# Score matmuls of two neighbouring units alternate, into two banks

### What is the reference?

```python
q = split(einsum('btc,oc->bto', layernorm(x), wq) + bq) * SCALE      # 16 heads of 16
k, v = split(ctx @ wk.T + bk), split(ctx @ wv.T + bv)
scores = einsum('bhrd,bhcd->bhrc', q, k)                             # 128 x 128 per head
attn = softmax(where(c <= r, scores, -inf))
x = x + tanh(g_xattn) * (merge(attn @ v) @ wo.T + bo)
w, e = top_k(softmax(layernorm(x) @ gate_w.T), 2)
expert = silu(einsum('nh,edh->ned', layernorm(x), expert_w) + expert_b)
x = x + tanh(g_ffn) * (sum_j w_j * expert[e_j]) @ combine_w.T
```

### What does the change do?

`scores(p, m)` now makes two units, 2m and 2m + 1, in one run of 12 matmuls: each matmul of the one is followed by the same matmul of the other, which uses another 32-row group of the array and the other bank. It starts when the row maxima of all units before are done. The four calls stand where units 0, 2, 3 and 6 stood: the places of units 1, 4, 5 and 7 are gone, so that unit 1 no longer stands ahead of the output projection. VectorE takes the row maxima 0 and 1 together, before `accumulate(3)`, and 2 and 3 together after the residual; 4 and 5 come one place earlier. The negated scores have four buffers in place of two, so a row maximum waits for the exponentials of four units before.

```diff
-        neg_s = sb("neg_s", [P, 2, 4, P])
+        neg_s = sb("neg_s", [P, 4, 4, P])
...
-            def scores(p, u):
-
-                s, g = divmod(u, 4)
-                rows = slice(32 * g, 32 * g + 32)
-                bank = S[u % 2]
-                if u == 0:
+            def scores(p, m):
+
+                if m == 0:
                     pe.wait_ge(q_split, 2 * p + 2)
                     pe.wait_ge(k_split, p + 1)
-                wait(pe, max_ready, 8 * p + u - 1)
+                wait(pe, max_ready, 8 * p + 2 * m)
                 for a in range(KC):
                     for n, (l, r) in enumerate(((q_hi, k_hi), (q_lo, k_hi), (q_hi, k_lo))):
-                        last = mm(bank[:, a * 256:(a + 1) * 256], l[rows, a, s, :],
-                                  r[rows, a, s, :, :], start=n == 0, stop=n == 2)
-                last.then_inc(s_done, 1)
+                        for j in range(2):
+                            s, g = divmod(2 * m + j, 4)
+                            rows = slice(32 * g, 32 * g + 32)
+                            last = mm(S[j][:, a * 256:(a + 1) * 256], l[rows, a, s, :],
+                                      r[rows, a, s, :, :], start=n == 0, stop=n == 2)
+                            if a == KC - 1 and n == 2:
+                                last.then_inc(s_done, 1)
...
                     expert_unit(p4, 7)
-                if on[2]:
-                    scores(p2, 1)
                 if on[3]:
                     pe.wait_ge(oTl_ready, p3 + 1)
                     output_projection(p3)
                 if on[2]:
-                    scores(p2, 2)
+                    scores(p2, 1)
...
                     transposed_exp(p2, 0)
-                    scores(p2, 3)
-                    scores(p2, 4)
+                    scores(p2, 2)
...
-                    scores(p2, 5)
                     transposed_exp(p2, 2)
                     times_v(p2, 1)
-                    scores(p2, 6)
+                    scores(p2, 3)
                 if on[1]:
                     pe.wait_ge(xTl_ready, p1 + 1)
                     queries(p1)
                 if on[2]:
-                    scores(p2, 7)
                     transposed_exp(p2, 3)
...
-                wait_alone(dve, exp_ready, 8 * p + u - 1)
+                wait_alone(dve, exp_ready, 8 * p + u - 3)
                 for j in range(4):
-                    last = v.tensor_tensor_reduce(neg_s[:, u % 2, j, :], S[u % 2][:, j * P:(j + 1) * P], causal,
+                    last = v.tensor_tensor_reduce(neg_s[:, u % 4, j, :], S[u % 2][:, j * P:(j + 1) * P], causal,
...
                 if on[2]:
                     row_max(p2, 0)
+                    row_max(p2, 1)
                 if on[4]:
                     accumulate(p4, 3)
                 if on[3]:
                     add_residual(p3)
                 if on[2]:
-                    row_max(p2, 1)
                     row_max(p2, 2)
+                    row_max(p2, 3)
```

### What does the profiler show before the change?

How to read it: one execution, slowest core, us unless ns; L and a number is a source line. 1 busy time by engine, 2 the same in 40 slices (tenths; PEclk the granted TensorE clock), 3 DMA queues, 4 the chain that set the end, 5 groups by cost and what they waited for, 6 DMA issues and landing times.

```text
span 1320.4 us, 31753 instructions
## 1 busy us (share of the span) xinstructions
PE 1240.8 (94%) x9176; PEld 1057.5 (80%) x9270; DVE 1037.2 (79%) x3994; ACT 922.8 (70%) x2192; POOL 588.0 (45%) x968
## 2 busy tenths in 40 slices
PE   4899999999999999999999999999999999999986
PEld 3788888888888888888888887888888888888874
DVE  3668778878888878888878888778887888788773
ACT  3677667777777777777678777677776677767653
POOL 4544345544444545445444444454543454444410
PEclk9789899989999989999999999899998999899897
DMA  5100100100000000100110000000010001010000
GB/s 152 38 25 17 33 16 32 32 16 32 32 16 32 32 32 16 32 32 16 32 32 29 18 32 26 22 32 32 16 32 19 28 32 32 16 32 17 9 9 16
DMA packets 39789, 37.78 MB, mean 29 GB/s; under 512 B 3257, under 2 KB 39761, under 8 KB 39761
## 3 DMA queue, kind: packets, MB, share of 16 engines
q1 hardware_dynamic: 39760, 37.43, 9.0%
HBM read 29.02 MB, written 8.39 MB: 28 GB/s over the span
## 4 chain that ended last, share of the span: by engine, by line
PE 82%; issue 8%; DVE 6%; ACT 1%; DVEq 1%; POOL 1%; DMA 0%; SPq 0%; POOLq 0%; ACTq 0%
PE bank L439 22%; PE bank L393 15%; PE bank L379 11%; PE bank L401 10%; PE bank L370 9%; PE bank L361 6%; PE bank L421 2%; PE bank L435 2%; PE bank L503 2%; DVE mix L918 2%; PE bank L422 2%; DVE oT_lo L818 2%; DVE o_sum L897 1%; PE bank L510 1%; DMA w_nat<-in_L_ffn_combine_w_dram 0%
## 5 line engine op out<-in xcount | busy, mean ns | idle before, releaser
L642 ACT ACTIVATE e_q<-neg_s,neg_max 128x128 f32<-128x128 f32 x1024 | 322.3, 393 | 29.3 <-DVE neg_max L873 29.3
L918 DVE SCALAR_TENSOR_TENSOR mix<-act_e,w_tok,mix 128x256 f32<-128x256 f32 x448 | 266.2, 651 | 6.0 <-ACT act_e L659 6.0
L873 DVE CUSTOM_DVE_ANT_0 neg_s<-bank,cst 128x128 f32<-128x128 f32 x1024 | 232.6, 283 | 25.5 <-ACT e_q L642 18.6
L439 PE MATMUL bank<-ew_hi,x2T_hi 128*128 128x512 f32 x512 | 251.3, 491 | 0.0
L880 DVE TENSOR_TENSOR e_lo<-bank,e_hi 128x512 f16<-128x512 f32 x256 | 175.9, 687 | 86.1 <-ACT e_hi L649 84.8
L649 ACT ACTIVATE e_hi<-bank 128x512 f16<-128x512 f32 x256 | 152.6, 596 | 107.6 <-PE bank L401 107.5
L659 ACT ACTIVATE act_e<-bank 128x512 f32<-128x512 f32 x256 | 152.1, 595 | 80.0 <-PE bank L439 79.1
L439 PE MATMUL bank<-ew_hi,x2T_lo 128*128 128x512 f32 x512 | 203.2, 397 | 0.0
L439 PE MATMUL bank<-ew_lo,x2T_hi 128*128 128x512 f32 x512 | 202.2, 395 | 0.0
L393 PE MATMUL bank<-k_hi,q_hi 32*128 32x256 f32 x512 | 170.8, 349 | 2.3 <-POOL q_lo L1133 1.5
L1077 POOL TENSOR_SCALAR k_round<-k 128x512 fp32r<-128x512 f32 x32 | 19.9, 623 | 334.5 <-ACT k L705 334.5
(11 more groups left out here) (139 smaller groups left out, 2835.4 us busy)
## 6 DMA issues: line engine op xcount, KB each, us to landing
x_in<-in_x_dram SPq DMA_DIRECT2D x32, 256.0 KB, 2.7
c_in<-in_ctx_dram SPq DMA_DIRECT2D x32, 256.0 KB, 2.9
x_res<-in_x_dram SPq DMA_DIRECT2D x32, 256.0 KB, 2.9
out_dram<-y SPq DMA_DIRECT2D x32, 256.0 KB, 2.1
w_nat<-in_L_ffn_expert_w_dram SPq DMA_DIRECT2D x8, 256.0 KB, 5.1
w_nat<-in_L_xattn_wq_dram SPq DMA_DIRECT2D x1, 256.0 KB, 5.1
w_nat<-in_L_xattn_wk_dram SPq DMA_DIRECT2D x1, 256.0 KB, 5.4
w_nat<-in_L_xattn_wv_dram SPq DMA_DIRECT2D x1, 256.0 KB, 5.6
```

Source lines behind the costliest of these rows:

```text
L439: last = mm(bank[:, :], l, r, start=False, stop=n == len(terms) - 1)
L642: last = nc.scalar.activation(e_q[:, u % 4, j, :], neg_s[:, u % 2, j, :], ACT.Exp, bias=neg_max[:, u, j:j + 1], scale=-1.0)
L873: last = v.tensor_tensor_reduce(neg_s[:, u % 2, j, :], S[u % 2][:, j * P:(j + 1) * P], causal, -1.0, 3.4e38, ALU.add, ALU.min, accum_out=n ...
L918: ins = v.scalar_tensor_tensor(out=mix[:, s, :], in0=term, scalar=w, in1=mix[:, s, :], op0=ALU.mult, op1=ALU.add)
```

### How fast was the old version?

| | |
|---|---|
| time, median of 3 runs | 1317.32 us (1314.94 to 1319.1) |
| span of the profiled execution | 1320.4 us |
| TensorE matmuls busy | 1240.8 us, 94% |
| VectorE busy | 1037.2 us, 79% |
| ScalarE busy | 922.8 us, 70% |
| GpSimd busy | 588.0 us, 45% |
| chain that ended last | PE 82%, issue 8%, DVE 6%; the score line L393 15% |
| score matmuls, 3 x 512, by operands | 170.8, 144.4 and 143.9 us busy (349, 293 and 292 ns each) |
| row maxima, 1024 instructions of L873 | 232.6 us busy, 283 ns each |

### Did it help?

Run time went down by 4.0%.

The changed kernel takes 1266.8 us (median; 1264.6 to 1268.1) against 1318.2 us before: a ratio of 0.960, 95% interval 0.957 to 0.964. That is 51.4 us, or 1.6 us for each of the 32 steps.

A forecast was written before the change was run, and what follows sets the result against it. TensorE's stream was taken as the bound. Savings of 2.3 us a step came to at most 74 us over 32 steps; 1.4 us a step, 45 us, was counted on, giving 1272 us, range 1238 to 1310 us.

The forecast's parts named there:

- the one forecast: In the score matmuls, two row groups run at once; an alternated pair costs little more than one unit, 0.9 us at full clock.
- The units that vanish: On TensorE, units 3 and 4 become one pair's slot (0.5 us), units 5 and 7 vanish (0.9 us each): 2.3 us a step.
- The unit ahead of the projection: Unit 1 goes from ahead of the output projection; its 0.9 us most likely turns into a longer wait there.
- ScalarE would not follow: Just behind the vanished units, ScalarE, busy 3.35 of 4 us, must follow an earlier TensorE; no separate size given.
- a row maximum now stands ahead of the last expert accumulation and the residual: On VectorE, row maximum 1 comes before that work, a reason not to expect all 2.3 us; no separate size given.
- The 1.4 us a step: Saving counted on per step over the kernel, out of 2.3 us: 45 us in all, so 1272 us.
- The rival to slower: Less overlap, half clock longer behind the projection's wait, transposes delayed: 0.7 us lost a step, 1340 us; slower 0.15.

### Why was the prediction right?

**The outcome.** 1272 us was predicted (1238 to 1310), 1266.8 us measured, from 1318.2. The main cause is the one forecast: matmuls of different 32-row groups run at the same time. A unit is 6 matmuls, the scores of 4 heads. Two alternated units, 12 matmuls, take 0.94 us at full clock, where one unit alone took 0.90 us. With the two units of a pair one after the other, all else as changed, a pair took 1.24 us and the kernel 1316.4 us, as long as before (ratio 0.998, 0.994 to 1.001; part of that is the clock's, see below); with both in the same row group, still alternated and in two banks, a pair took 1.62 us and the kernel 1449.9 us, part of it the clock's too. The Trainium skill's page "TensorEngine Tiling (Array Packing)", section "Tiling Modes", says that different tiles of the array can load weights and multiply in parallel; the trace agrees, with 0.94 us against 1.62 us.

**How much of it is array and how much clock.** To hold the clock, TensorE was kept busy with spare matmuls through its wait for the low attention part (the low half of the attention output, which VectorE makes for the output projection). The kernel before then took 1289.7 us, pairs one after the other 1281.1 us, and the alternated ones 1250.8 us. So with the clock held the change is worth 39 us: 30 from the alternation and some 9 from the rest (units that stand together and so overlap in part even in turn, other places, maxima in twos, four buffers); no run took these apart. The 9 are within the two kernels' intervals (ratios 0.979, 0.973 to 0.985, and 0.974, 0.971 to 0.978, to the kernel before); their steps differ by 0.18 us (38.08 and 37.90), 6 us a run. The other 12 us of the 51 are the clock's: behind that wait the kernel before loses 27 us by the medians (in its profiled execution, seven steps of 42.3 us and three of 39.2 us among steps of 38.1), the changed one only 16 us (3.4 us at 1.2 GHz in every step, of which VectorE's work hides more than half), and the one with pairs in turn 35 us.

**The units that vanish.** The prediction saved 0.5 us on two units that were neighbours already and 0.9 us each on two single ones, 2.3 us in each of the 32 steps (passes of the kernel's order, one for each pair of sequences). TensorE's list bears this out: the two neighbours took 1.49 us and take 0.94, and the others' places are gone.

**The unit ahead of the projection.** One more unit stood ahead of the output projection, where TensorE waits for the low attention part. It was said that dropping its 0.9 us there would most likely only lengthen that wait. Right: the wait grew from 1.4 to 2.3 us in each step.

**What eats the rest.** The prediction counted on 1.4 of 2.3 us and gave two reasons: ScalarE would not follow, and a row maximum now stands ahead of the last expert accumulation and the residual. The trace bears out the second and not the first. With the clock held, a step fell by 1.2 us (38.08 to 36.88). The missing 1.1 us are two waits of TensorE for VectorE, 0.61 us for the mixture (the sum of the expert outputs) and 0.52 us for row maxima in the step read (21.1 and 18.3 us over the run). VectorE had no idle time from the low attention part through the row maxima behind the residual. With the row maximum moved ahead of it, the last part of the accumulation started 2.29 us behind the low attention part, and 1.44 us before; with one more in the stretch, its row maxima ended 6.16 us behind it, and 5.31 us before. The 0.85 us are one unit's row maxima each time. No run moved these row maxima back, so this part is read from the trace alone. Waits of TensorE on results fed by ScalarE came to 4.6 us over the whole changed run (1.5 us before).

**The step that was mis-sized.** The 1.4 us a step was a sum without a clock term. It should have been 1.2 us for the array and, over the run, 12 us for the clock; that 1272 us came so near is in part luck, as a saving some 6 us too large made up for half of a clock term that was left out. The step read for the prediction happened to be one of the seven long ones, with 10.2 us at half clock, and nothing told that most steps around it had none. The rival to slower, a longer wait that keeps the clock at half for longer, had the wait right and the outcome wrong: the wait is longer, the stretch at half clock shorter (3.4 us in place of 10.2 us, though in every step). In the runs with pairs in turn or in one row group the same 2.3 us wait did bring back steps of 42.8 and 44.3 us. Why the clock comes back after 3.4 us in every step of the changed kernel, and only after 10.2 us in the long steps of the kernel before and up to 13.7 us with pairs in turn or in one row group, stays open; no run told these apart.

### What carries over to other kernels?

Matmuls that use few rows of the array should stand next to matmuls in other row groups, alternated in the program and not in blocks: that made 12 of them as cheap as 6. The Trainium skill's page "TensorEngine Tiling (Array Packing)", section "Restrictions and Gotchas", says that different row tiles can't use one PSUM bank at the same time; by that, a change like this needs two banks, and no run here shows it. Before a trace's step is taken for the kernel's, compare the lengths of many steps with their granted clock; and if an idle wait of the main engine recurs, fill it with harmless work once, to see what the clock costs (27 us of 1317 here) and what the change is worth without it.

### What did the runs show of the hardware that was not expected?

- An idle wait of 1.4 us in each step was enough to cost clock in 10 of 29 steady steps, in seven of them 10.2 us at half clock; with six spare matmuls in it there was none in the steady steps, and the kernel was 27 us faster with more work.
- Six matmuls of one row group followed by six of another overlap in part without alternation: 1.24 us in place of 1.62 us. The second six began 0.34 us after the first, when three of those had started, so that matmuls of two row groups do not start strictly in the program's order. With a wait for a row maximum of VectorE ahead of the second six, as the kernel before had it, they took 1.49 us.
- The same 3.4 us at half clock cost different amounts: 1.1 us in the three steps of 39.2 us of the kernel before, and 0.66 us a step in the changed one (37.54 against 36.88 us), where VectorE's list sets most of the stretch.
